# First x on two sets of partitions, and the scores of two images in 74 rows

### Which function is being tuned?

```python
h = patchify(x) @ W_proj.T + b_proj + pos_emb          # 64 x 36 x 256
h = concat([cls_tok, h])                               # 64 x 37 x 256
q, k, v = split(layernorm(h) @ W_qkv + b_qkv)          # 16 heads of 16
attn = softmax(q @ k.T) / sqrt(256)                    # 37 x 37 per head
h = h + (attn @ v) @ W_out + b_out
h = h + bit_linear(silu(conv1d(bit_linear(layernorm(h), w1))), w2)
```

### What does the change do?

Each part of the first x is loaded in two transfers: the upper eight pixel rows of each patch to partitions from 0, the lower eight to partitions from 64. VectorE unfolds the one half and ScalarE the other (ten and six rows before). The table of positions is loaded straight into `posz`, with the projection's bias as a row of its own that the product with `spread` adds, and the sum on VectorE is gone. Queries are kept with 37 zero columns behind each image. The scores of the first image of a pair are a product with (its queries, zeros), those of the second a product with (zeros, its queries), added into the same 74 rows. All that follows reads 74 rows in place of 101, up to the transposed probabilities; values and their output stay at 64 and 37 rows. The lists of steps of all engines are put in new orders.

```diff
-        qT = sb("qT", [P, EC, GT])
+        qT = sb("qT", [P, EC, GI, PAIR])          # PAIR = 2 * TOKENS = 74
-        pT = sb("pT", [P, 2, NTRI, SPAN])         # SPAN = 64 + TOKENS = 101
+        pT = sb("pT", [P, 2, NTRI, PAIR])
...
+        def x_half(part, low):
+            n = (LATER if part else SOONER) * GRID
+            return folded[SECOND_ROW * low:SECOND_ROW * low + n, part]
...
-                sp.dma_start(folded[part_rows(part)], x_rows[rows]).then_inc(x_folded[part], 16)
+                for low in range(2):
+                    sp.dma_start(x_half(part, low), x_rows[rows, low * PATCH // 2:(low + 1) * PATCH // 2])\
+                        .then_inc(x_folded[part][low], 16)
...
+            pool.memset(qT[:, :, :, TOKENS:PAIR], 0.0).then_inc(q_gaps, 1)
...
-            act.dma_start(posb[1:TOKENS, 1, :],
-                          b_proj.rearrange("(a e) -> a e", a=1).to_broadcast([TOKENS - 1, E])).then_inc(ld_tab, 16)
+            act.dma_start(posz[1:TOKENS, :], pos).then_inc(ld_tab, 16)
+            act.dma_start(posz[SECOND_ROW:SECOND_ROW + 1, :], b_proj.rearrange("(a e) -> a e", a=1)).then_inc(ld_tab, 16)
...
             def score_rows(g, p, half):
                 for m in range(EC):
+                    queries = qT[:, m].rearrange("p b q -> p (b q)")
                     for i in range(2):
                         img = 2 * p + i
-                        w = 64 if i == 0 else TOKENS
+                        first = img * PAIR - i * TOKENS
                         for a in range(2):
                             rows = slice((2 * a + half) * WIDE, (2 * a + half + 1) * WIDE)
                             col = (half * EC + m) * ROW_HEADS * TOKENS
-                            ins = pe.matmul(bank(score_bank(g, p) + a)[64 * i:64 * i + w, col:col + ROW_HEADS * TOKENS],
-                                            qT[rows, m, img * TOKENS:img * TOKENS + w],
-                                            kb[rows, m, img].rearrange("p h k -> p (h k)"), start=True, stop=True)
+                            ins = pe.matmul(bank(score_bank(g, p) + a)[0:PAIR, col:col + ROW_HEADS * TOKENS],
+                                            queries[rows, first:first + PAIR],
+                                            kb[rows, m, img].rearrange("p h k -> p (h k)"), start=(i == 0), stop=(i == 1),
+                                            skip_group_check=True)
...
-                    ins = transpose(bank(2 + j // 3)[0:TK, (j % 3) * SPAN:(j % 3 + 1) * SPAN], flat[0:SPAN, a:a + TK])
+                    ins = transpose(bank(2 + j // 3)[0:TK, (j % 3) * PAIR:(j % 3 + 1) * PAIR], flat[0:PAIR, a:a + TK])
...
-                                        pT[0:TK, p % 2, j, 64 * i:64 * i + w],
+                                        pT[0:TK, p % 2, j, TOKENS * i:TOKENS * i + w],
```

More of the change, by code:

```diff
@@ L49 @@
 ROW_HEADS = WIDE // DH
+PAIR = 2 * TOKENS
 TRI = 3
@@ L62 @@
 WARM = 8
-UNFOLD = 10
 TAPS_PE = (0, 2, 4, 6)
@@ L211, in build @@
         w_low = [sem("w1_low"), sem("w2_low")]
-        x_folded = [sem("x_folded_first"), sem("x_folded_second")]
+        x_folded = [[sem("x_folded_%d%d" % (part, low)) for low in range(2)] for part in range(2)]
         unfolded = [[sem("unfolded_%d%d" % (part, low)) for low in range(2)] for part in range(2)]
-        folded = vblk[:, :, :, :, :].rearrange("p k b j d -> p (k b j d)")\
-            .rearrange("p (i n) -> p i n", i=PATCH)[:, :, 0:GRID * STRIP]
+        folded = vblk_room[:, :].rearrange("p (a i n) -> p a i n", a=2, i=PATCH // 2)[:, :, :, 0:GRID * STRIP]
         bias_at = bank(0)[:, 0:3 * EC]
@@ L224, in xr_rows, with half_of_xr @@
             return xr[part_rows(part)].rearrange("p w (i k) -> p i w k", i=PATCH)
[L226 to L232, removed]
+        def x_half(part, low):
+            n = (LATER if part else SOONER) * GRID
+            return folded[SECOND_ROW * low:SECOND_ROW * low + n, part]
+        def half_of_xr(part, low):
+            return xr_rows(part)[:, low * PATCH // 2:(low + 1) * PATCH // 2].rearrange("p i w k -> p w i k")
         def upto(name, g, n=None):
@@ L417, in build @@
         GPSIMD_FIRST = """
-            var1.0 var1.1 var1.2 var1.3 var1.4 residual.0 residual.1 var2.0 residual.2 residual.3 var2.1 var2.2
-            residual.4 var2.3 var2.4 quant1.0 quant1.1 quant1.2
+            var1.0 var1.1 var1.2 var1.3 var1.4 residual.0 residual.1 var2.0 residual.2 residual.3 residual.4
         """
         GPSIMD_PERIOD = """
-            quant1.3 quant1.4 +var1.0 +residual.0 +var1.1 +residual.1 +var1.2 +var1.3 +var1.4 quant2.0 quant2.2
-            +diag.0 quant2.4 +residual.2 +residual.3 +residual.4 +var2.0 +var2.1 +diag.1 +diag.2 +var2.2 +var2.3
-            +diag.3 +var2.4 +quant1.0 +quant1.1 +quant1.2
+            var2.1 var2.2 var2.3 var2.4 quant1.0 quant1.1 quant1.2 diag.0 quant1.3 quant1.4 diag.1 +var1.0
+            +residual.0 diag.2 +var1.1 +residual.1 +var1.2 +var1.3 +var1.4 quant2.0 diag.3 quant2.2 quant2.4
+            +residual.2 +residual.3 +var2.0 +residual.4
         """
         GPSIMD_LAST = """
-            quant1.3 quant1.4 quant2.0 quant2.2 quant2.4
+            var2.1 var2.2 diag.0 var2.3 var2.4 quant1.0 quant1.1 quant1.2 quant1.3 quant1.4 diag.1 diag.2 diag.3
+            quant2.0 quant2.2 quant2.4
         """
@@ L511, in build @@
-            turn_probs.5 exp.6 turn_out.3 turn_weights.1 turn_out.4 turn_probs.6 turn_out.5 exp.7 turn_probs.7
-            turn_out.6 turn_out.7
+            unfold.1 pixels.0 pixels.1 pixels.2 pixels.3 pixels.4 pixels.5 unfold.3 pixels.6 pixels.7 pixels.8
+            pixels.9 pixels.10 pixels.11 turn1.0 keep_vals.0 turn1.1 turn1.2 turn1.3 keep_vals.1 qk.0 qk.1 qk.2
+            keep_vals.2 qk.3 turn1.4 keep_vals.3 keep_vals.4 exp.0 qk.4 exp.1 turn_probs.0 qk.5 turn_probs.1 qk.6
+            exp.2 qk.7 turn_probs.2 exp.3 raise_weights.0 raise_weights.1 turn_probs.3 turn_out.0 exp.4 turn_out.1
@@ L523, in build @@
-            +turn_out.7
+            exp.7 turn_out.5 turn_probs.7 turn_out.6 turn_out.7 +pixels.0 +pixels.1 +pixels.2 +pixels.3 +pixels.4
+            +pixels.5 +pixels.6 scaled1.0 scaled1.1 scaled1.2 scaled1.3 +pixels.7 scaled1.4 turn_quant.0
+            turn_quant.1 turn_quant.2 rbc.0 +pixels.8 +pixels.9 +pixels.10 +pixels.11 hidden.0 hidden.1 hidden.2
+            silu.0 +turn1.0 hidden.3 hidden.4 silu.1 +turn1.1 +keep_vals.0 silu.2 hidden.5 silu.3 +keep_vals.1
+            +turn1.2 load_silu.0 silu.4 silu.5 hidden.6 +turn1.3 +turn1.4 +keep_vals.2 hidden.7 +keep_vals.3
@@ L524, in build @@
+            silu.6 +qk.0 silu.7 +qk.1 +qk.2 +qk.3 +keep_vals.4 +qk.4 +qk.5 quant2.1 +qk.6 +qk.7 quant2.3 quant2.5
+            +exp.0 +turn_probs.0 +exp.1 +turn_probs.1 +exp.2 +turn_probs.2 +turn_out.0 +exp.3 +exp.4 +turn_out.1
+            +turn_probs.3 +exp.5 +turn_out.2 +turn_probs.4 +turn_probs.5 +turn_out.3 +exp.6 +turn_out.4
+            +turn_probs.6
         """
         SCALAR_LAST = """
-            scaled1.0 scaled1.1 scaled1.2 scaled1.3 scaled1.4 turn_quant.0 turn_quant.1 turn_quant.2 rbc.0
@@ L527, in build @@
-            hidden.1 silu.0 hidden.3 silu.1 silu.2 hidden.5 load_silu.0 silu.3 silu.4 hidden.7 silu.5 silu.6
-            silu.7 quant2.1 quant2.3 quant2.5
+            exp.7 turn_out.5 turn_probs.7 turn_out.6 load_silu.0 turn_out.7 scaled1.0 scaled1.1 scaled1.2
+            scaled1.3 scaled1.4 turn_quant.0 turn_quant.1 turn_quant.2 rbc.0 hidden.1 hidden.3 silu.0 silu.1
+            silu.2 hidden.5 silu.3 silu.4 hidden.7 silu.5 silu.6 silu.7 quant2.1 quant2.3 quant2.5
         """
@@ L551, in unfold @@
                 if low:
-                    act.wait_ge(x_folded[part], 16)
-                    act.activation(strip(xr_rows(part), low), strip_of(part, low), ACT.Copy).then_inc(unfolded[part][low], 1)
+                    act.wait_ge(x_folded[part][low], 16)
+                    act.activation(half_of_xr(part, low), x_half(part, low).rearrange("p i (w k) -> p w i k", w=GRID), ACT.Copy).then_inc(unfolded[part][low], 1)
             def pixels(g, f):
@@ L597, in qk @@
                 if m < EC:
-                    act.activation(qT[:, m, n * HALF:(n + 1) * HALF], src, ACT.Identity, bias=bias[:, 0, m:m + 1])\
+                    act.activation(qT[:, m, n * HI:(n + 1) * HI, 0:TOKENS], src.rearrange("p (b q) -> p b q", b=HI), ACT.Identity,
+                                   bias=bias[:, 0, m:m + 1])\
                         .then_inc(S["qk_evac"], 1)
@@ L694, in build @@
         TENSOR_FIRST = """
[L695 to L703, removed]
+            table.0 table.1 warm.0 table.2 wpt.0 wpt.1 pixels.0 wpt.2 pixels.1 pixels.2 pixels.3 pixels.4 pixels.5
@@ new lines, in build @@
+            patch.0 patch.1 pixels.6 pixels.7 warm.1 pixels.8 warm.2 pixels.9 pixels.10 pixels.11 turn1.0 patch.2
+            turn1.1 vals.0 patch.3 turn1.2 biases.0 vals.1 patch.4 turn1.3 vals.2 qk.0 qk.1 qk.2 qk.3 turn1.4
```

(103 more changed lines are left out.)

56 lines of the change are left out of this document (17 added, 39 removed).

### Where does the old version spend its time?

The page is one execution under the profiler, slowest core; times in us unless marked ns, Lnnn a source line. Parts: engine busy times, 40 slices in busy tenths (PEclk is TensorE's granted clock), DMA queues, the critical chain, the costliest instruction groups (busy, mean ns, idle before and its releaser), DMA issues.

```text
span 361.2 us, 8405 instructions
## 1 busy us (share of the span) xinstructions
PE 322.9 (89%) x3345; PEld 245.5 (68%) x3349; DVE 281.9 (78%) x621; ACT 220.5 (61%) x405; POOL 76.8 (21%) x129
## 2 busy tenths in 40 slices
PE   3879999998888899998997999998888999979877
PEld 1667867787666577886675778876666778837634
DVE  1586435998699779876999698796997798777966
ACT  1232157664876786558775784568667865545923
POOL 0052100023231142014031070022311430340012
PEclk9688999999999899999998999999998999999989
DMA  7990035700000322910000327700003120000002
GB/s 152 211 309 0 0 99 125 130 2 2 2 2 0 89 51 85 174 26 3 0 2 0 96 60 157 110 3 2 0 1 94 48 81 4 2 1 2 1 0 69
DMA packets 47012, 19.81 MB, mean 55 GB/s; under 512 B 38322, under 2 KB 46205, under 8 KB 46973
## 3 DMA queue, kind: packets, MB, share of 16 engines
q1 hardware_dynamic: 46731, 19.07, 23.0%
q10 hardware_dynamic: 242, 0.21, 0.3%
HBM read 14.27 MB, written 5.00 MB: 53 GB/s over the span
## 4 chain that ended last, share of the span: by engine, by line
PE 51%; DVE 29%; ACT 6%; issue 5%; DMA 5%; POOL 3%; SPq 0%; POOLq 0%; DVEq 0%; ACTq 0%
PE ps L732 11%; PE ps L836 7%; PE ps L790 7%; PE ps L811 6%; PE ps L893 6%; DVE region L1336 5%; DMA vblk<-in_x_dram 5%; PE ps L822 4%; PE ps L918 3%; DVE hs L1288 3%; PE ps L970 2%; DVE acc L1304 2%; PE ps L956 2%; DVE acc L1296 2%; ACT xn L631 2%
## 5 line engine op out<-in xcount | busy, mean ns | idle before, releaser
L790 PE MATMUL ps<-wpT,patT 128*128 128x256 f32 (+1 forms) x240 | 57.7, 393 | 0.0
L790 PEld LDWEIGHTS ps<-wpT,patT 128*128 128x128 f32 (+1 forms) x240 | 44.7, 190 | 8.8 <-issue 0.6
L616 ACT ACTIVATE pT<-ps 111x606 f32<-111x606 f32 x32 | 21.7, 677 | 30.7 <-PE ps L732 30.6
L1194 DVE TENSOR_REDUCE mxb<-ps 101x16 f32<-101x592 f32 x32 | 24.6, 769 | 16.6 <-PE ps L836 16.2
L811 PE MATMUL ps<-xlnT,wqkv 128*128 128x296 f32 x128 | 35.6, 418 | 1.1 <-ACT kb L603 1.1
L654 ACT ACTIVATE acc<-hs,cb,cw 128x592 f32<-128x592 f32 x28 | 24.1, 895 | 18.8 <-DVE hs L1288 14.3
L1288 DVE TENSOR_TENSOR hs<-ps,rbc 128x592 f32<-128x592 f32 x32 | 24.2, 768 | 11.4 <-ACT rbc L643 8.4
L480 POOL TENSOR_TENSOR small<-small 128x1 f32<-128x1 f32 x20 | 15.5, 777 | 71.8 <-DVE small L1169 71.8
L836 PE MATMUL ps<-kb,qT 32*37 32x74 f32 (+1 forms) x1024 | 29.0, 233 | 2.0 <-DVE probs L1202 0.4
L484 POOL TENSOR_TENSOR small<-small 128x1 f32<-128x1 f32 x20 | 11.1, 557 | 90.1 <-DVE small L1241 90.1
L811 PEld LDWEIGHTS ps<-xlnT,wqkv 128*128 128x128 f32 x128 | 23.3, 192 | 9.4 <-issue 3.0
(11 more groups left out here) (128 smaller groups left out, 655.9 us busy)
## 6 DMA issues: line engine op xcount, KB each, us to landing
xr<-in_x_dram SPq DMA_DIRECT2D x18, 288.0 KB, 5.4
region<-in_L_ffn_w_dram SPq DMA_DIRECT2D x2, 1024.0 KB, 16.0
out_dram<-h SPq DMA_DIRECT2D x16, 128.0 KB, 1.8
vscr<-v SPq DMA_DIRECT2D x4, 408.0 KB, 2.7
vblk<-vscr SPq DMA_DIRECT2D x12, 127.5 KB
vblk<-in_x_dram SPq DMA_DIRECT2D x1, 1080.0 KB, 9.8
vblk<-vscr SPq DMA_DIRECT2D x12, 76.5 KB
q<-in_L_tok_W_proj_dram SPq DMA_DIRECT2D x1, 768.0 KB, 11.0
```

The costliest lines, as they stand in the source:

```text
L790: ins = pe.matmul(ring_at(g, "patch", t)[0:r, 0:E], patT[:, c, t * P:t * P + r], wpT[:, c, :], start=(c == 0), stop=(c == PC - 1))
L1194: dve.tensor_reduce(mx, sview(g, p), AX.X, ALU.max).then_inc(S["mx"], 1)
```

### What were the times without the change?

| what | before |
|---|---|
| median of 3 runs | 362.35 us (361.91 to 363.96) |
| profiled execution: its time, its span | 363.0 us, 361.2 us |
| busy PE / VectorE / ScalarE / GpSimd | 89% / 78% / 61% / 21% of the span |
| score matmuls (L836) | 1024 instructions, 29.0 us busy, 32x74 |
| transposes of probabilities (L732, 101x101) | 192 instructions, 25.7 us busy |
| ScalarE copies of them (L616, 111x606) | 32, 677 ns each |
| loads of the first x | 1,080 KB, then 648 KB |
| share of the chain: PE, DVE, DMA | 51%, 29%, 5% |

### Faster or slower?

Run time went up by 7.3%.

The changed kernel took 392.9 us (median of six runs, 386.2 to 399.7) against 362.1 us: 1.0725 times the time of before, 95% interval 1.0678 to 1.0773. Its runs lie in two clusters, 386 to 389 us at a mean granted clock of 0.925 to 0.942, which the ratio compares, and 396 to 400 us at 0.901 to 0.914, to which the profiled run belongs (399.7 us, span 397.9); the profiled run of before had 0.962.

The account below looks back on a forecast made before the run. The prediction took the first load of x and each group's attention, its waits almost wholly through TensorE, to carry the sum: 362.4 - 4.5 + 7.5, about 365.4 us, with 355 to 373 eight times in ten.

Parts of the forecast that it names:

- 4.5 us gained at the front: Front, first load of x: x lands sooner until TensorE's own table, transposes and patches limit it; -4.5 us.
- 7.5 us lost in the attention: Attention of all groups: net +8.5 us from scores and transposes, less perhaps 1; +7.5 us in the sum.
- Net +8.5 us: Attention: +15 us for score products over 32 pairs, -6.5 us for shorter transposes.
- where VectorE ends the wait: Attention: less perhaps 1 us off the net +8.5 us where VectorE ends the wait.
- Only two can run at once: Attention scores: 74-row results straddle both output halves; start spread 0.25 to about 0.5 us, +0.24 per half, +15 us overall.
- Transposes of 74 columns instead of 101: Attention: six transposes shrink from 0.76 to about 0.56 us, -6.5 us over all pairs.
- x on twice the partitions at twice the rate: Front: if rate follows partitions, x's parts take about 2.8 and 2.3 us, not 5.4 and 4.5; second lands nearly 5 sooner.
- The rival named for the other side: Attention scores: a half's two products still overlap at 74 rows, costing nothing; about 352 us; faster by over 0.5%: 0.3.

### Why was the prediction wrong?

Forecast was 365.4 us: 4.5 us gained at the front, where the first x would land sooner, and 7.5 us lost in the attention. The direction was right, the size far off; measured were 392.9 us. The main cause of the outcome is the 74-row scores: with them alone put back, the changed kernel took 354.4 us. They cost twice: about 16 us because the score products take longer at full clock, and, by the account that follows, some 15 to 28 us, differing from run to run, because TensorE's granted clock halves in some attentions.

The step that failed was the sum of the attention: 15 us for score products that run two at a time instead of four, less 6.5 us for shorter transposes, "Net +8.5 us", of which 1 was taken off where VectorE ends the wait. It priced every product at the full clock that the trace of before showed in the attentions, and had no term for the clock. Between the spans of the changed kernel's profiled run (397.9 us) and of the kernel with the scores put back (352.7 us) lie 45.2 us: the third and fourth attentions account for 14.9 and 21.5 of them, at a mean clock of 0.70 and 0.56. Taking off the 4.3 us by which the second attention, at full clock, was longer, the clock cost about 28 us (14.9 + 21.5 - 2 x 4.3). Of the other 17, 1.8 lie ahead of the first scores (49.9 against 48.1 us), and about 16 are the longer products. For the runs of 386 to 389 us, at mean clocks of 0.925 to 0.942, the same account leaves some 15 to 18 us for the clock. Without any loss of clock it gives 354.4 + 16, about 370 us, inside the forecast range of 355 to 373; but that near fit is partly luck, as the transposes gave none of their 6.5 us, and front and orders gave 7.6 instead of 4.5.

What brings the clock down was tried in the kernel before. Two dense 128x128 products added per pair made the attention 29.5 us long and left the clock at 1.00 in the attentions, 370.9 us in all; two products of the same duration on 32x32 weights brought it to a mean of 0.59 in one attention, 388.3 us in all. Every score product done twice, four at a time, did it too (394.9 us). So it isn't the length of the stretch, nor the two-at-a-time order as such: in these kernels the clock falls where products that use little of the array fill more of the attention, though TensorE is shown busy. That this is also what the 74-row scores do to it is argued from the likeness; their use of the array was not varied alone. The Trainium skill, page "TensorE: Matmul & The Clock Gate", Part 1, says that the gate follows how busy the engine has been and knows two levels; the trace agrees with the two levels (1.00 and 0.50 in narrow windows), and does not show the engine less busy at the fall (1.00 us of each microsecond).

The other steps, one by one:

- "Only two can run at once" at 74 rows, +0.24 us per half: right in size. Sixteen products end in 0.75 us where they took 0.47, and a half takes 0.68 instead of 0.40 us on the chain, +0.28. The single starts in the traces show it: before, in groups of four (166, 173, 175 and 182 ns after 151.00 us, then 230, 237, 239 and 246); after, in pairs (159 and 166 ns after 148.10 us, then 226 and 232). The Trainium skill, page "TensorEngine Tiling (Array Packing)", Tiling Modes, lists tiles of 32x64 and of 32x128; 74 columns fit only the latter, and the pairs agree. Whether the pairing comes from the 74 rows or from the second product adding into the rows of the first was not separated.
- Transposes of 74 columns instead of 101, -6.5 us: did not come. Six took 0.74 us instead of 0.76. Their weights are the probabilities, 111 columns wide in both kernels, and six loads took 0.66 us in both. I took the moving columns for the limit; the unchanged load times speak for the load instead. The Trainium skill, page "TensorE: Matmul & The Clock Gate", Part 2, says that a load's time goes with its columns; the trace agrees in so far as 74 rows instead of 101, at the same 111 columns, took the same 0.66 us.
- x on twice the partitions at twice the rate, landing 5 us sooner: wrong. The rate stayed at a little over 200 GB/s for the first part and rose from about 150 to 180 for the second, which landed at 17.2 us instead of 19.0. The low rate beside W_proj's 390 in the trace of before was read as an effect of the number of partitions; that had not been separated from the form of the transfer. The Trainium skill, page "DMA: Bandwidth & Descriptors", Rules for kernel authors, advises against two transfers to disjoint partition halves, as both share the same DMA engines; the trace agrees, as the halves of the first part landed one behind the other, at 6.5 and 9.6 us.
- The front's 4.5 us did not come that way either. The first scores started at 49.9 us instead of 50.8 in the changed kernel, at 48.1 with the scores put back, and at 46.3 in the kernel with one dense product per pair, whose front is the changed kernel's. From 28 to 36 us the mean clock was 0.57, 0.79 and 1.00 in the profiled runs of the three, and twelve products of the patches, at about 30 us in the chain, took 5.12, 3.74 and 2.59 us. So what the front was worth hung on the clock as well, and it had no term for it either.
- The new orders were given no term. With the scores put back, the rest of the change gained 7.6 us. Of the 8.5 us between the profiled spans (361.2 and 352.7), 2.7 lie ahead of the first scores, 4.6 in the last three attentions (25.0 instead of 26.7, 26.4 and 26.5 us), and the rest in the feed-forward and the end.
- The rival named for the other side, that the products of a half overlap at 74 rows as before and cost nothing more, did not occur: a half took 0.28 us more.

Open remain how thin or how frequent such products must be, and why the mean clock of one kernel differs so from run to run. One of the six runs of the kernel before took 370.2 us, the others 360.7 to 364.0; its clock is not on record, so it is open whether that kernel can lose it too. One dense product of 512 columns per pair did not hold the clock of the changed kernel (397.8 us, one of the three attentions with it at 0.58 in the profiled run).

### What carries over to other kernels?

Before replacing small products that run side by side by wider ones that don't, count what the widest side does to the array: here products of 74 rows, added into one place, started two at a time where those of 64 and 37 rows had started four at a time. A stage of thin products that runs at the high clock may be near losing it, and a little more of them can cost well over what it lasts (here about 16 us of longer products came with 15 to 28 us lost to the clock), so read the granted clock of the stage after every change. And when a change bundles several things, put back one: the rest of this one is worth 7.6 us.

### What was not expected of the hardware?

- The clock fell with no idle time shown on TensorE in the microseconds of the fall, and not for as long in each run: the same changed kernel took 386 to 400 us at mean clocks of 0.942 down to 0.901, and the kernel before with the 74-row scores alone 388 to 431 us, 0.951 to 0.837.
- Two products per pair on a sixteenth of the array cost more than two on the whole of it: 388.3 against 370.9 us, most of it by the clock.
- Transposes with 27% fewer moving columns took the same 0.74 to 0.76 us per six, with the same 0.66 us of weight loads.
